# Smaller GpSimd sums, an earlier bounds' chain, and three steps in other places, in a two-layer graph kernel

### Which function is being tuned?

```python
h = relu(layernorm(x))
x = x + (h @ W0[0] + Tx1 @ W0[1] + Tx2 @ W0[2]) + bias   # Tx1 = L h, Tx2 = 2 L Tx1 - h, L = -D^-1/2 A D^-1/2
h = relu(layernorm(x))
x = x + sum over i = 0..6 of X_i @ W1[:, i, :]            # X_0 = h, X_1..3 = A h, A A h, A A A h, X_4..6 the same again
```

### What was edited?

GpSimd adds the three weight blocks one at a time, and forms xb and R0 tile by tile, alternating. The Gram product and the two tiny matmuls of the bounds move one to two products forward on TensorE and use bank `psT[1]` (that of the last tile of pass 0). On DVE the scalars of the second layer stand right behind the bounds' chain, ahead of the low parts of pass 1 and of `first_sum(4)`. ScalarE makes the second layer's high weights after four high parts instead of after eight. The first transposes of the second norm come after the whole of product 6 of pass 1, and the fourth HV product before column 0 of pass 2.

```diff
+        b_ps = psT[1][:, 0:P]
...
-            nc.gpsimd.tensor_tensor(wcat[1][:, 0:3, :], wcat[1][:, 0:3, :], wcat[1][:, 4:7, :], ALU.add).then_inc(w1_ready, 1)
+            for k in range(3):
+                nc.gpsimd.tensor_tensor(wcat[1][:, k, :], wcat[1][:, k, :], wcat[1][:, k + 4, :], ALU.add).then_inc(w1_ready, 1)
...
-                nc.gpsimd.tensor_tensor(xb[:, a * Q:(a + 1) * Q, :], x_in[:, a * Q:(a + 1) * Q, :],
-                                        bias_b[:, :].unsqueeze(1).broadcast_to([P, Q, F]), ALU.add).then_inc(xb_done, 1)
-
-            for a in range(2):
-                pool.wait_ge(hw_copied, 2 * (a + 1))
-                pool.wait_ge(xb_done, a + 1)
-                nc.gpsimd.tensor_tensor(R0[:, a * Q:(a + 1) * Q, :], xb[:, a * Q:(a + 1) * Q, :],
-                                        HW[:, a * Q:(a + 1) * Q, 0, :], ALU.add).then_inc(r0_done, 1)
+            for t in range(M):
+                nc.gpsimd.tensor_tensor(xb[:, t, :], x_in[:, t, :], bias_b[:, :], ALU.add).then_inc(xb_done, 1)
+                pool.wait_ge(xb_done, t + 1)
+                pool.wait_ge(hw_copied, t // 2 + 1)
+                nc.gpsimd.tensor_tensor(R0[:, t, :], xb[:, t, :], HW[:, t, 0, :], ALU.add).then_inc(r0_done, 1)
...
-            weights_hi()
+                if t == Q - 1:
+                    weights_hi()
...
+                    if t == M - 1:
+                        pe.wait_ge(b_bound_read, 1)
                 elif p == 1:
                     pe.wait_ge(r_made, r_count(0, t))
-                    if t == 0:
-                        pe.wait_ge(b_bound_read, 1)
...
             product(0, 2, range(M))
+            pe.wait_ge(hw_copied, Q)
+            pe.wait_ge(w1_ready, 3)
+            gram_of([wcat[1][:, i, :] for i in range(NB[1])], b_ps).then_inc(gram, 1)
             product(0, 3, range(M))
-            product(0, 4, range(Q))
-            pe.wait_ge(r_made, r_count(0, 0))
-            pe.wait_ge(w1_ready, 1)
-            gram_of([wcat[1][:, i, :] for i in range(NB[1])], psY[0][:, 0:P]).then_inc(gram, 1)
-            product(0, 4, range(Q, M))
+            pe.wait_ge(b_cols, 1)
+            nc.tensor.matmul(b_ps[0:5, :], upper_half(bcolp[:, :]), ident_bf[:, :], start=True,
+                             stop=True).then_inc(b_row_ps, 1)
+            product(0, 4, range(M))
+            pe.wait_ge(b_row, 1)
+            nc.tensor.matmul(b_ps[:, 0:5], ones_rows_bf[:, :], bdiag[:, :], start=True, stop=True).then_inc(b_bc_ps, 1)
             product(0, 5, range(M))
...
-            product_behind(1, 3, M - 2)
-            product(1, M - 2, range(Q + 2))
+            product_behind(1, 3, M - 1)
             pe.wait_ge(xn_act, M - 2)
             pe.wait_ge(xn_dve, 1)
             pe.wait_ge(xn_pool, 1)
             norm_transposes(2, psW[0])
-            product(1, M - 2, range(Q + 2, M))
             product(1, M - 1, range(M))
             hv_products(0)
             hv_products(1)
             hv_products(2)
+            hv_products(3)
             column_of_product(0)
-            hv_products(3)
...
-            first_sum(5)
-            for t in range(4):
-                first_lo(t)
-            first_sum(6)
-            for t in range(4, 6):
-                first_lo(t)
-            first_sum(7)
-            for t in range(6, M):
-                first_lo(t)
-
             nc.vector.tensor_scalar(wback1[:, :], bound[:, 3:4], 0.5 / (PART * H_SCALE), None, ALU.mult)
...
             n_ev = step(nc.vector.tensor_scalar(ev4[:, :], back[:, 0:M], c4inv[:, :], None, ALU.mult))
+            for t in range(4):
+                first_lo(t)
+            first_sum(4)
+            first_sum(5)
+            for t in range(4, 6):
+                first_lo(t)
+            first_sum(6)
+            first_sum(7)
+            for t in range(6, M):
+                first_lo(t)
...
             def second_state(t):
 
                 dve.wait_ge(y_done, y_count(1, t))
+                dve.wait_ge(r0_done, t + 1)
...
-            dve.wait_ge(r0_done, 2)
```

More of the change, by code:

```diff
@@ L301, in weights_hi @@
                 act.wait_ge(w1_scaled, 1)
-                act.wait_ge(w1_ready, 1)
+                act.wait_ge(w1_ready, 3)
                 nc.scalar.activation(Wh[:, :], wcat[1][:, 0:NB[1], :].rearrange("p k o -> p (k o)"), ACT.Copy,
@@ L594, in _ @@
             product(0, 2, range(M))
+            pe.wait_ge(hw_copied, Q)
+            pe.wait_ge(w1_ready, 3)
+            gram_of([wcat[1][:, i, :] for i in range(NB[1])], b_ps).then_inc(gram, 1)
             product(0, 3, range(M))
-            product(0, 4, range(Q))
-            pe.wait_ge(r_made, r_count(0, 0))
-            pe.wait_ge(w1_ready, 1)
-            gram_of([wcat[1][:, i, :] for i in range(NB[1])], psY[0][:, 0:P]).then_inc(gram, 1)
-            product(0, 4, range(Q, M))
-            product(0, 5, range(M))
[L602 to L608, removed]
+            pe.wait_ge(b_cols, 1)
[4 more added lines that the diff above has]
+            nc.tensor.matmul(b_ps[:, 0:5], ones_rows_bf[:, :], bdiag[:, :], start=True, stop=True).then_inc(b_bc_ps, 1)
+            product(0, 5, range(M))
+            product(0, 6, range(M))
             product(0, 7, range(M))
@@ L857, in _ @@
             dve.wait_ge(dve_step, n_sq)
-            nc.vector.tensor_reduce(squares[:, 3:4], psY[0][:, 0:P], AX.X, ALU.max).then_inc(b_squares, 1)
+            nc.vector.tensor_reduce(squares[:, 3:4], b_ps, AX.X, ALU.max).then_inc(b_squares, 1)
             first_sum(2)
@@ L862, in _ @@
                                     ALU.bitwise_and).then_inc(b_cols, 1)
-            first_sum(3)
             dve.wait_ge(b_row_ps, 1)
-            n = step(nc.vector.tensor_reduce(bmax[:, :], psY[0][0:5, 0:P], AX.X, ALU.max))
+            n = step(nc.vector.tensor_reduce(bmax[:, :], b_ps[0:5, :], AX.X, ALU.max))
             dve.wait_ge(dve_step, n)
             nc.vector.tensor_scalar(bdiag[:, :], ident_bf[0:5, 0:5], bmax[:, :], None, ALU.mult).then_inc(b_row, 1)
-            first_sum(4)
+            first_sum(3)
             dve.wait_ge(b_bc_ps, 1)
-            nc.vector.tensor_scalar(bound[:, :], psY[0][:, 0:5], 2.0, 2.0 ** -50, ALU.mult, ALU.max).then_inc(b_bound_read, 1)
+            nc.vector.tensor_scalar(bound[:, :], b_ps[:, 0:5], 2.0, 2.0 ** -50, ALU.mult, ALU.max).then_inc(b_bound_read, 1)
             dve.wait_ge(b_bound_read, 1)
```

### What did one profiled run look like?

One profiled execution on the slowest core, in us unless ns is written; L12 is line 12 of the kernel. 1 busy time (PEld: TensorE's weight loads), 2 busy tenths in 40 slices (PEclk: granted clock), 3 DMA queues, 4 the chain that ended last, 5 costly groups with the idle time before them and its releaser, 6 DMA issues.

```text
span 94.9 us, 3078 instructions; the slowest of 8 cores (93.7 to 94.9 us)
## 1 busy us (share of the span) xinstructions
PE 86.0 (91%) x1270; PEld 73.9 (78%) x1270; DVE 59.1 (62%) x226; ACT 39.8 (42%) x82; POOL 17.9 (19%) x39
## 2 busy tenths in 40 slices
PE   0997979997997999999997999999999999999990
PEld 0333457886864999889996948958999999999990
DVE  2180789999877994788997776412497085604211
ACT  6000598786635930055302278569275053300000
POOL 2000315223440299200002008113100000000000
PEclk9999999999999999999999999999999999999999
DMA  1979999950000000000000000000000000000421
GB/s 44 258 218 298 311 324 326 342 176 5 7 0 0 0 7 0 0 7 0 3 7 3 0 0 7 0 0 0 7 0 0 7 0 0 7 0 0 112 67 48
DMA packets 3037, 6.15 MB, mean 65 GB/s; under 512 B 336, under 2 KB 1616, under 8 KB 3024
## 3 DMA queue, kind: packets, MB, share of 16 engines
q1 hardware_dynamic: 3024, 5.97, 20.6%
HBM read 5.44 MB, written 0.52 MB: 63 GB/s over the span
## 4 chain that ended last, share of the span: by engine, by line
PE 55%; DVE 19%; ACT 10%; DMA 8%; issue 3%; POOL 2%; SPq 1%; ACTq 0%; DVEq 0%; POOLq 0%
DMA A<-in_adj_dram 8%; PE psW L505 6%; PE psW L502 6%; PE psW L503 6%; ACT ATh L289 6%; DVE ATl L728 4%; PE psT L502 4%; PE psT L505 3%; PE psT L503 3%; DVE ATl L737 3%; PE psY L502 3%; PE psY L505 3%; PE psY L503 3%; ACT Zh L307 3%; POOL AZl L225 2%
## 5 line engine op out<-in xcount | busy, mean ns | idle before, releaser
L502 PE MATMUL psW<-Zh,ATh 128*128 128x128 f16 x132 | 23.8, 219 | 0.0
L505 PE MATMUL psW<-Zl,ATh 128*128 128x128 f16 x132 | 23.8, 219 | 0.0
L503 PE MATMUL psW<-Zh,ATl 128*128 128x128 f16 x132 | 23.8, 219 | 0.0
L505 PEld LDWEIGHTS psW<-Zl,ATh 128*128 128x128 f16 x132 | 12.9, 98 | 0.1
L503 PEld LDWEIGHTS psW<-Zh,ATl 128*128 128x128 f16 x132 | 12.9, 98 | 0.0
L502 PEld LDWEIGHTS psW<-Zh,ATh 128*128 128x128 f16 x132 | 12.9, 98 | 0.0
L502 PE MATMUL psT<-Zh,ATh 128*128 128x128 f16 x72 | 12.5, 219 | 0.0
L503 PE MATMUL psT<-Zh,ATl 128*128 128x128 f16 x72 | 12.5, 219 | 0.0
L505 PE MATMUL psT<-Zl,ATh 128*128 128x128 f16 x72 | 12.5, 219 | 0.0
L289 ACT ACTIVATE ATh<-A,scale 128x1024 f16<-128x1024 f32 x8 | 9.2, 1149 | 6.7 <-DVE scale L709 6.6
L502 PE MATMUL psY<-Zh,ATh 128*128 128x128 f16 x60 | 11.4, 219 | 0.0
(11 more groups left out here) (193 smaller groups left out, 208.3 us busy)
## 6 DMA issues: line engine op xcount, KB each, us to landing
A<-in_adj_dram SPq DMA_DIRECT2D x8, 512.0 KB, 10.7
x_in<-in_x_dram SPq DMA_DIRECT2D x2, 256.0 KB, 3.6
out_dram<-result SPq DMA_DIRECT2D x8, 64.0 KB, 1.8
w_in<-in_L_gnn_weight_dram SPq DMA_DIRECT2D x1, 448.0 KB, 14.6
w_in<-in_L_gnn_Ws_dram SPq DMA_DIRECT2D x1, 192.0 KB, 7.2
bias_b<-in_L_gnn_bias_dram SPq DMA_DIRECT2D x1, 64.0 KB, 14.3
```

The costliest lines, as they stand in the source:

```text
L502: nc.tensor.matmul(y_tile(p, t), h, z[:, k, :], start=first, stop=False)
L503: nc.tensor.matmul(y_tile(p, t), l, z[:, k, :], start=False, stop=False)
L505: last = nc.tensor.matmul(y_tile(p, t), h, zl[:, k, :], start=False, stop=(k == M - 1 and (p != 2 or t % 2 == 1)))
```

### How long did it take before?

| what | value |
|---|---|
| time, median of 3 runs (lowest to highest) | 97.45 us (97.15 to 97.6) |
| profiled execution: its time, its span | 96.89 us, 94.9 us |
| busy share of the span: PE, DVE, ACT, POOL | 91%, 62%, 42%, 19% |
| granted TensorE clock, all slices | full |
| Gram product of the second layer's weights starts (L396) | 36.57 us |
| bound read by DVE (L870) | 40.04 us |
| pass 1: issue of its second and third matmul | 42.05 and 42.36 us |

### Faster or slower?

The kernel now needs 1.0% less time.

The changed kernel takes 96.31 us against 97.38 us for the kernel before (medians of 6 runs each); the ratio is 0.990, with a 95% interval of 0.9864 to 0.9937. One run of each kernel (100.4 us before; 98.39 us after, the profiled one, with core 1 at a mean granted clock of 0.965) was slow and is left out of the ratio, and without it the medians are 97.30 and 96.31 us. The change makes the kernel about 1 us faster.

The account below looks back on a forecast made before the run. From about 30 us on TensorE was taken to bound the kernel, so removed idle time should reach the end almost whole. 0.68 - 0.25 + 0.23 - 0.1 = about 0.6 us gained: 96.85 us, range 96.2 to 97.5.

Parts of the forecast that it names:

- the start of pass 1: At 42.05 us the second pass loses about 0.25 us to its first low part; counted as -0.1 in the sum.
- the wait at the second norm's transposes goes: Second norm's transposes wait 0.68 us for the tile GpSimd normalises; this wait was to vanish, gaining 0.68 us.
- a new one comes before the first HV product: TensorE gets sooner to the transposed state's low half, ready only 0.15 us ahead: 0.25 us of new waiting.
- an x2 about 1 us earlier: Second-layer scalars leave the time before x2, so x2, statistics and normalised tiles come about 1 us earlier.
- With six matmuls more ahead of the transposes: At the second norm, six more matmuls before the transposes were to help remove their 0.68 us wait.
- the fourth HV product ahead of the column hides that gap: Before the new state's first adjacency product TensorE idles 0.23 us; the fourth HV product placed there gains it.
- I expect this to eat the chain's lead, so the gap at 42 us stays.: Nineteen small GpSimd sums until about 42 us cover bounds' chain and scalars, eating the roughly 2 us lead; gap stays.

### Why was the prediction right, and where its sum was wrong?

The main cause: the Gram product with which the bounds' chain begins starts one and a half products (2.02 us) earlier on TensorE, in a bank that is free at that time, and DVE has the bound 2.01 us earlier. This lead pays for the scalars ahead of pass 1's low parts (1.45 us more between bound and first low part) and leaves 0.56 us by which the low parts come earlier. TensorE is busy from there to the end at full granted clock (1.000). Three idle times went (times are counted from the start of a small matmul just ahead of the first pass, which the change leaves as it was): 0.29 us at the start of pass 1, 0.48 us net between there and the first HV product, 0.27 us ahead of column 0 of pass 2; together 1.04 us, and the measured time fell from 97.38 to 96.31 us. Behind the fifth HV product both kernels take the same 30.95 us. Added one after the other, the traces give 0.28 us to the two new places on TensorE, 0.32 us to the earlier chain, and 0.44 us to the scalars' place behind it.

- **Direction and range were right.** The prediction was 96.85 us with 96.2 to 97.5; measured 96.31 us, at the low end. The gain was forecast as 0.6 us and was about 1 us. Nearly all of that difference is one term, the start of pass 1, forecast as a loss of 0.1 us and measured as a gain of 0.29.
- **Right in the sum: the wait at the second norm's transposes goes, and a new one comes before the first HV product.** Forecast 0.68 less 0.25 us, 0.43 net; measured 0.48. The reason given for the first, an x2 about 1 us earlier, held: it came 1.23 us earlier. "With six matmuls more ahead of the transposes" (their new place) was no part of the cause: with the transposes alone put back to the old place the kernel took 95.39 us against 97.04 (ratio 0.9834), and no wait came back. The two new places alone left transposes and first HV product at their old times. The new wait came by another way than forecast. The prediction had TensorE arrive sooner at a low half that is just in time; with the transposes put back the first HV product started 0.32 us sooner and TensorE did not wait. It is the new place of the transposes, counted on the gaining side, that delays the transposed state: the first HV product then waits for its low half, a loss of 0.31 us in the changed kernel, and without this step the change would gain 1.35 us in the trace.
- **Right: the fourth HV product ahead of the column hides that gap.** Forecast 0.23; measured 0.27, and 0.28 with the two new places alone (96.81 against 97.04 us).
- **Wrong: "I expect this to eat the chain's lead, so the gap at 42 us stays."** The gap is that at the start of pass 1, and this is the term of -0.1 us that was in truth +0.29. The prediction let GpSimd's small sums hold the small DVE operations until the lead was gone. Between the bound and the first low part they held three of the five operations of eight elements per partition: 0.39, 0.47 and 0.31 us, against 0.23, 0.22 and 0.22 with GpSimd idle; the other two took 0.22. Each of the three ended within 0.03 us of a sum's end (the longest at 40.39 + 0.47 us, its sum at 40.38 + 0.46). Operations of one element per partition, the most of the chain, took 0.14 to 0.21 us with or without a sum beside them. So the whole row from the bound to the first low part took 3.36 us beside small sums and 2.87 us with large ones, which were over 0.36 us behind the bound: 0.49 us lost, of a lead of 2.01, as much as the three together. The Trainium skill (SBUF — State Buffer, "Who interferes with whom") says that a VectorE instruction in a two-port mode and a GpSimd instruction lock each other out for the whole of one of them. The longest of the three agrees, 0.47 against 0.22 us, though no run shows which mode it ran in; that the one-element operations stay free is what this trace adds.
- **The small sums themselves bring almost nothing.** With the large sums put back the ratio was 0.9892 (0.986 to 0.9925), that of the whole change 0.990; the traces put 0.07 us between them. The large sums still held two operations, to 0.86 and 1.11 us, but ahead of the chain, and the first tiny matmul followed the Gram product after 1.67 us, as in the changed kernel.
- **The scalars' place is worth 0.44 us, and only behind the earlier chain.** With the scalars alone put back in the changed kernel the time was 96.24 us against 97.04 (0.9928), x2 came 0.91 us later and 0.35 us of waiting returned at the transposes. Moved ahead alone, in the kernel before, they made it slower (1.005, interval 1.0009 to 1.009): TensorE then waited 1.3 us for the first low part of pass 1. In the changed kernel DVE does them where it would partly have waited for ScalarE's high parts (0.48 us before the first low part, and more between the first four). So scalars that take 1.86 us there, ahead of the low parts, delay the last of these by 0.61 us only, and x2 no longer has the scalars in front of it.

Not tried: the earlier chain by itself, without the other moves. Its own share, 0.32 us with the scalars behind, is the difference of two traces (from the mark to the last matmul 63.17 us for the changed kernel with the scalars put back, 63.49 us for the kernel before with the two new places alone), and it includes the small sums and the places of two sums of DVE that moved with the chain.

### What carries over to other kernels?

When one engine is busy to the end, add up its idle times and ask of each what has to come earlier; moving the waiting step back in the order, as with the transposes here, handed half of the wait to the next one that needs its result. Off-path work can be put ahead of urgent work only into time that another move has opened: the same move gained 0.44 us behind an earlier chain and lost 0.34 us without it. Before counting a contention against a chain, look which of its operations the trace shows held, and where in the chain they stand.

### What was not expected of the hardware?

DVE operations on one element per partition ran in 0.14 to 0.21 us while GpSimd summed beside them, as without it; of five operations on eight three were held and took 0.39, 0.47 and 0.31 us there, against 0.23, 0.22 and 0.22 us with GpSimd idle. And a large sum of 1.25 us need not hold what runs near it: a five-element operation took 0.95 us when it started in the middle of one and 0.17 us when it started where one ended and the next began.
